# GpSimd's second residual sum replaced by a store of x2 and an accumulating DMA into the output

## The chip, the core and the metric

The kernel runs on one core of a Trainium2 chip. The metric is the device time of one execution in microseconds (us), the median of several runs; a profiled execution, taken apart from the timed ones, gives the trace. Engines are named PE (TensorE's matmuls; PEld are its weight loads), DVE (VectorE), ACT (ScalarE), POOL (GpSimd) and SP (SyncE); a q behind a name (SPq) is the engine's own queue at work, for instance issuing a DMA.

## What is computed

One transformer-like block over 8 sequences of 512 tokens with 128 features, all in float32. The first half is a state-space layer with 16 states, the second half a shared expert and two routed experts. The reference, cut to the parts that matter here:

```python
h = _layernorm(x, axis=-1) * (1 + ca) + sa
x = x + ga * _L0_attn_ref(h, ...)            # the kernel calls this x2
h = _layernorm(x, axis=-1) * (1 + cb) + sb
x = x + gb * _L0_ffn_ref(h, ...)             # x2 plus the scaled output of the experts

# _L0_attn_ref: for every feature and each of 16 states, along the tokens
s = A_t * s + Bx_t ; ssum = s.sum(-1) ; y = C * ssum + D_param * xs
# _L0_ffn_ref: three nets (shared, expert 0, expert 1), 128 -> 512 -> 128, relu between
```

The change concerns the last line only: how x2 and gb * (experts) are added and brought to the output.

## The kernel before

Features lie on the 128 partitions and one sequence of 512 tokens is a tile of 128x512 float32, 256 KB. A first phase (to about 57 us) normalises and projects all sequences. Then comes a loop of stages written out by hand for each engine. In stage i the state-space scans of sequence i run, sequence j = i-1 is mixed and normalised the second time and begins its experts, and sequence f = i-2 ends its experts. Each engine has its own list of steps s = 0 to 15 in a stage and runs it strictly in that order; semaphores alone tie the engines together.

What each engine does in a stage:

- DVE: 16 scans (L745), five of the eight products that feed them (L732), the sum for the next dt (L705), and for sequence j the mixing, `residual1` (L767: writes x2 of sequence j into `x2_two[:, j % 2]`, L776), `normalise2` and `mask_first`.
- ACT: 16 decays (L495), twelve relus of the experts (L557), the second normalisation's steps, and `scale_net` (L560): once the twelve output matmuls of sequence f are done, it writes gb * (experts + bias) into `net_sb` (L564).
- PE: the projections of sequence j and the experts' matmuls (L364 and L373).
- POOL: seven additions of states (`add`, L866, 128x1024 each), three products (`multiply`, L846), `make_u`, `sum_pair`, `mask_second`, and at step 9 `residual2` (L874): out_sb = net_sb + x2 of sequence f (L878).
- SP: issues the DMAs. For each stage eight loads `spread_b` (L211) of the next sequence's B rows, each behind a wait for the product that read the slot before; after the fifth of them `store_out` (L213), which waits for `residual2` and stores `out_sb` (L215); at the end `store_b` (L202).

`out_sb` and `net_sb` are single buffers. `scale_net(f)` waits for `residual2(f-1)`, `residual2(f)` waits until the store of f-1 has landed, and `residual1(j)` waits for `residual2(j-2)` before it writes over x2. Of the last sequence (number 7, LAST) all but the experts is done by 324 us; after that only experts run. Its sum stands on DVE instead of POOL (`last_residual`, L797), its store follows on SP, and SP waits at the end until all eight stores have landed (L241).

Of the kernel before, what the change touches and what calls it, by code (L numbers as in the profile page):

```python
# [8 lines left out]
ALU = mybir.AluOpType  # L9
ACT = mybir.ActivationFunctionType  # L10

BATCH, T, D = 8, 512, 128
# [39 lines left out]
def adaln_kernel(nc, x, xT, cols, conv_rows, wsq, wmod, wlow, w1, w2, ident, b_dram, outT):  # L52
    ctx = ExitStack()
    with ctx:
        def sb(name, shape, dt=FP32):
            return ctx.enter_context(nc.sbuf_tensor(name, shape, dt))

        def sem(name):
            return ctx.enter_context(nc.semaphore(name))
# [20 lines left out]
        b2_gb = sb("b2_gb", [128, BATCH])  # L80
# [41 lines left out]
        x2_two = sb("x2_two", [128, 2, T])  # L122
# [2 lines left out]
        x2_norm = sb("x2_norm", [128, T])  # L125
        h2 = sb("h2", [128, NETS, T])
        g_ring = sb("g_ring", [128, G_RING, T])
        net_sb = sb("net_sb", [128, T])
        out_sb = sb("out_sb", [128, T])

        bank = ctx.enter_context(nc.psum_tensor("bank", [128, 8, 512], FP32))

# [3 lines left out]
        net_out, misc = bank[:, 6, :], bank[:, 7, :]  # L136
# [21 lines left out]
        attn_done, x2_done, cen2_mm, sq2_done = sem("attn_done"), sem("x2_done"), sem("cen2_mm"), sem("sq2_done")  # L158
# [1 line left out]
        xn2_done, h2_done, gate_mm = sem("xn2_done"), sem("h2_done"), sem("gate_mm")  # L160
        first_done, second_done = sem("first_done"), sem("second_done")
        hid_mm, hid_done, net_mm, net_scaled = sem("hid_mm"), sem("hid_done"), sem("net_mm"), sem("net_scaled")
        out_done, stored = sem("out_done"), sem("stored")

        LAST = BATCH - 1

        def seq(tile, b):
            return tile[:, b * T:(b + 1) * T]
# [8 lines left out]
        def wait_bu(eng, i, g):  # L177

            if g in POOL_GROUPS:
                eng.wait_ge(bu_pool, len(POOL_GROUPS) * i + POOL_GROUPS.index(g) + 1)  # L180
            else:
                eng.wait_ge(bu_dve, len(DVE_GROUPS) * i + DVE_GROUPS.index(g) + 1)
# [9 lines left out]
        @block.sync  # L192
        def _(sp):
            x_v = x.rearrange("b (c p) d -> p b c d", p=128)

            def load_x(n):
                first, end = X_LOADS[n]
                sp.dma_start(x_tok[:, first:end], x_v[:, first:end]).then_inc(ld_x[n], 16)

            def store_b(p):  # L200
                sp.wait_ge(b_copied, p + 1)
                sp.dma_start(b_dram[p], b_sb[:]).then_inc(b_stored, 16)  # L202

            def spread_b(p, g):

                if g == 0:
                    sp.wait_ge(b_stored, 16 * (p + 1))
                if p > 0:
                    wait_bu(sp, p - 1, g)
                rows = b_dram[p, PAIR * g:PAIR * g + PAIR, :].partition_broadcast(128)  # L210
                sp.dma_start(b_rep[:, g], rows).then_inc(b_loaded[g], 16)  # L211

            def store_out(f):  # L213
                sp.wait_ge(out_done, f + 1)
                sp.dma_start(outT[:, f * T:(f + 1) * T], out_sb[:]).then_inc(stored, 16)  # L215

            load_x(0)
            sp.dma_start(ident_sb[:], ident).then_inc(ld_ident, 16)
            load_x(1)
            sp.dma_start(wsq_sb[:], wsq).then_inc(ld_wsq, 16)  # L220
            sp.dma_start(conv_rep[:], conv_rows.partition_broadcast(128)).then_inc(ld_conv, 16)
            load_x(2)
            sp.dma_start(wlow_sb[:], wlow).then_inc(ld_wlow, 16)
            load_x(3)
            load_x(4)
            sp.dma_start(w1_sb[:], w1).then_inc(ld_w1, 16)
            sp.dma_start(w2_sb[:], w2).then_inc(ld_w2, 16)
            sp.dma_start(x_res[:], xT).then_inc(ld_xT, 16)
            store_b(0)
            for g in range(GROUPS):  # L230
                spread_b(0, g)
            store_b(1)
            for i in range(BATCH + 2):
                for g in range(GROUPS):
                    if i + 1 < BATCH:
                        spread_b(i + 1, g)
                    if g == 4 and 0 <= i - 2:
                        store_out(i - 2)
                if i + 2 < BATCH:
                    store_b(i + 2)  # L240
            sp.wait_ge(stored, 16 * BATCH)  # L241

        @block.tensor
        def _(pe):
# [185 lines left out]
        def _(act):  # L430
# [128 lines left out]

            def scale_net(f):  # L560
                act.wait_ge(net_mm, TILES * f + TILES)
                if f > 0:
                    act.wait_ge(out_done, f)
                nc.scalar.activation(net_sb[:], net_out, ACT.Identity, bias=b2_gb[:, f:f + 1],  # L564
                                     scale=mod[:, 5, f:f + 1]).then_inc(net_scaled, 1)

            def last_steps():
# [15 lines left out]
            for i in range(BATCH):  # L583
                j, f = i - 1, i - 2
                mix, rest = 0 <= j < BATCH, 0 <= f
                for s in range(STATES):
# [14 lines left out]
                    if rest and s == 7:  # L601
                        scale_net(f)
# [20 lines left out]
        def _(dve):  # L623
# [143 lines left out]
            def residual1(j):  # L767
                dve.wait_ge(o_mm, j + 1)
                nc.vector.scalar_tensor_tensor(misc, misc, mod[:, 2, j:j + 1], seq(zs_all, j),
                                               ALU.mult, ALU.mult).then_inc(attn_done, 1)  # L770
                dve.wait_ge(attn_done, j + 1)
                if j >= 2:
                    dve.wait_ge(out_done, j - 1)
                if j == 0:
                    dve.wait_ge(ld_xT, 16)
                nc.vector.tensor_tensor(x2_two[:, j % 2], misc, seq(x_res, j), ALU.add).then_inc(x2_done, 1)  # L776
# [15 lines left out]
            def last_second():  # L792
                dve.wait_ge(first_done, BATCH)
                dve.wait_ge(hid_mm, TILES * LAST)
                nc.vector.tensor_tensor(h2[:, 2], h2[:, 0], h2[:, 1], ALU.subtract).then_inc(second_done, 1)

            def last_residual():  # L797
                dve.wait_ge(net_scaled, BATCH)
                dve.wait_ge(stored, 16 * LAST)
                nc.vector.tensor_tensor(out_sb[:], net_sb[:], x2_two[:, LAST % 2], ALU.add).then_inc(out_done, 1)  # L800

            for i in range(BATCH + 2):
                j, f = i - 1, i - 2
                mix, scanning = 0 <= j < BATCH, i < BATCH
                for s in range(STATES):
# [22 lines left out]
                    if mix and s == 12:  # L828
                        mask_first(j)
                        if j == LAST:  # L830
                            last_second()
            last_residual()

        @block.gpsimd
        def _(pool):
# [21 lines left out]
            def add(i, g):  # L857
                pool.wait_ge(scan_done, STATES * i + PAIR * g + PAIR)
                if g == 1:
                    if i > 0:  # L860
                        pool.wait_ge(sum_done, i)
                    first = s_ring[:, (GROUPS * i) % S_RING]
                else:
                    pool.wait_ge(added, ADDS * i + g - 1)
                    first = s_acc[:]
                nc.gpsimd.tensor_tensor(s_acc[:], first, s_ring[:, (GROUPS * i + g) % S_RING], ALU.add).then_inc(added, 1)  # L866

            def sum_pair(i):
                pool.wait_ge(added, ADDS * i + ADDS)
                if i > 0:  # L870
                    pool.wait_ge(cs_done, i)
                nc.gpsimd.tensor_tensor(s_sum[:], s_acc[:, 0], s_acc[:, 1], ALU.add).then_inc(sum_done, 1)

            def residual2(f):  # L874
                pool.wait_ge(net_scaled, f + 1)
                if f > 0:
                    pool.wait_ge(stored, 16 * f)
                nc.gpsimd.tensor_tensor(out_sb[:], net_sb[:], x2_two[:, f % 2], ALU.add).then_inc(out_done, 1)  # L878

            def mask_second(j):  # L880
                pool.wait_ge(first_done, j + 1)
                if j > 0:
                    pool.wait_ge(hid_mm, TILES * j)
                nc.gpsimd.tensor_tensor(h2[:, 2], h2[:, 0], h2[:, 1], ALU.subtract).then_inc(second_done, 1)
# [12 lines left out]
            for i in range(BATCH + 1):  # L897
                j, f = i - 1, i - 2
                scanning = i < BATCH
                for s in range(STATES):  # L900
                    if s == 0 and scanning and i > 0:
                        add(i - 1, GROUPS - 1)
                        sum_pair(i - 1)
                    if scanning and s == 1:
                        multiply(i, 3)
                    if s == (9 if i == 0 else 3) and i + 1 < BATCH:
                        make_u(i + 1)
                    if scanning and s in (4, 6, 8, 10, 12, 14):
                        add(i, s // 2 - 1)
                    if scanning and s == 7:  # L910
                        multiply(i, 6)
                    if 0 <= f < LAST and s == 9:
                        residual2(f)
                    if i + 1 < BATCH and s == 11:
                        multiply(i + 1, 0)
                    if 0 <= j < LAST and s == 14:
                        mask_second(j)


# [40 lines left out]
```

## Time and profile before

| what | value |
|---|---|
| time, median of 3 runs | 350.44 us (350.18 to 351.03) |
| the profiled execution: its own time | 352.17 us |
| its span on the core | 350.3 us |
| mean granted TensorE clock in it | 0.903 |
| busy share of the span | PE 77%, DVE 75%, ACT 62%, POOL 65% |

The span runs from the first to the last instruction that the trace shows; 1.87 us of the profiled execution's time lie around it. Busy shares are means over the first phase, eight stages and an end in which DVE and POOL have almost nothing left to do. "a <- b" in a list of waits reads: a stood idle until b was done.

### The profile page before, as it was taken

The page shows a single profiled execution, that of the slowest core. Times are in us where ns is not written, and L with a number is a line of the kernel's source. Part 1 is how long each engine was busy: PE and PEld are TensorE (multiplying, and loading weights), DVE is VectorE, ACT ScalarE, POOL GpSimd, SP SyncE. Part 2 cuts the span into 40 slices and gives each one's busy share as a digit, 9 for nine tenths or more (in the row PEclk, how much of TensorE's full clock was granted, in tenths as well). Part 3 has the DMA queues.
Part 4 walks back from the last instruction along what each step waited for, and adds up shares of the span by engine and source line. Part 5 has one row for each costly group of instructions (what it writes and reads, how often), then busy time and mean ns, then how long its engine had stood idle before and what let it go on. Part 6 is the DMA issues. An engine that isn't in the chain of part 4 may idle for free.

```text
span 350.3 us, 2606 instructions
## 1 busy us (share of the span) xinstructions
PE 270.4 (77%) x584; PEld 109.1 (31%) x584; DVE 263.2 (75%) x352; ACT 218.5 (62%) x349; POOL 228.1 (65%) x118
## 2 busy tenths in 40 slices
PE   3298484400579997998899699979969995999995
PEld 3143230000114332442344244324413441443441
DVE  2867256999998997799989989978996999722000
ACT  1125878657367857877786687678675667435442
POOL 1411150599999989959997997999699867500100
PEclk9999986555569998999999999989996999899999
DMA  7950850674453316350752453153415000000000
GB/s 208 338 229 4 275 204 2 242 245 159 140 181 115 130 60 213 120 177 13 229 188 89 123 211 126 57 213 128 171 37 174 2 0 30 1 0 0 30 2 30
DMA packets 16048, 42.87 MB, mean 122 GB/s; under 512 B 1632, under 2 KB 6112, under 8 KB 15904
## 3 DMA queue, kind: packets, MB, share of 16 engines
q1 hardware_dynamic: 15744, 42.28, 35.6%
q10 hardware_dynamic: 288, 0.42, 0.4%
q8 instruction: 5, 0.08, 0.1%
q14 instruction: 11, 0.09, 0.1%
HBM read 40.34 MB, written 2.36 MB: 122 GB/s over the span
## 4 chain that ended last, share of the span: by engine, by line
PE 58%; ACT 17%; DVE 14%; issue 7%; POOL 2%; DMA 1%; ACTq 0%; DVEq 0%; POOLq 0%
PE bank L364 22%; PE bank L373 19%; DVE s_ring L745 4%; PE bank L349 3%; PE bank L328 3%; ACT bank L495 2%; POOL s_acc L866 2%; ACT g_ring L557 2%; ACT h L549 2%; PE bank L336 2%; PE bank L332 2%; DVE bu_ring L732 2%; ACT net_sb L564 2%; DVE x_norm L782 1%; DVE dt_ring L705 1%
## 5 line engine op out<-in xcount | busy, mean ns | idle before, releaser
L745 DVE TENSOR_TENSOR_SCAN s_ring<-bank,bu_ring 128x512 f32<-128x512 f32 x128 | 152.3, 1214 | 18.1 <-ACT bank L495 17.6
L866 POOL TENSOR_TENSOR s_acc<-s_acc,s_ring 128x1024 f32<-128x1024 f32 x47 | 110.6, 2353 | 18.4 <-DVE s_ring L745 16.9
L557 ACT ACTIVATE g_ring<-bank,cols_sb 128x512 f32<-128x512 f32 x96 | 66.1, 688 | 65.7 <-PE bank L364 65.6
L364 PE MATMUL bank<-h,w_sb 128*128 128x512 f32 x192 | 102.7, 626 | 0.0
L373 PE MATMUL bank<-g_ring,w_sb 128*128 128x512 f32 x192 | 99.4, 602 | 0.0
L495 ACT ACTIVATE bank<-dt_ring,a_neg 128x512 f32<-128x512 f32 x128 | 87.5, 689 | 14.2 <-DVE s_ring L745 13.8
L846 POOL TENSOR_TENSOR bu_ring<-b_rep,u_two 128x1024 f32<-128x1024 f32 x24 | 56.6, 2362 | 0.1
L364 PEld LDWEIGHTS bank<-h,w_sb 128*128 128x128 f32 x192 | 38.2, 199 | 49.2 <-issue 47.7
L373 PEld LDWEIGHTS bank<-g_ring,w_sb 128*128 128x128 f32 x192 | 36.1, 193 | 51.6 <-issue 41.8
L732 DVE TENSOR_TENSOR bu_ring<-b_rep,bank 128x1024 f32<-128x1024 f32 x40 | 48.0, 1200 | 0.0
L866 POOL TENSOR_TENSOR s_acc<-s_ring 128x1024 f32<-128x1024 f32 x8 | 18.9, 2359 | 15.8 <-DVE s_ring L745 15.8
L878 POOL TENSOR_TENSOR out_sb<-net_sb,x_two 128x512 f32<-128x512 f32 x7 | 8.9, 1269 | 27.8 <-ACT net_sb L564 27.8
L349 PE MATMUL bank<-h,gate_rep 128*128 128x512 f32 x16 | 10.4, 739 | 19.4 <-ACT h L549 19.4
L328 PE MATMUL bank<-xs_all,m_c 128*128 128x512 f32 x16 | 9.7, 693 | 18.3 <-DVE dt_ring L705 18.3
L840 POOL TENSOR_TENSOR a_rstd<-a_var,half_neg 128x8 f32<-128x8 f32 (+1 forms) x5 | 7.0, 1403 | 21.9 <-DVE a_var L651 21.9
L855 POOL TENSOR_TENSOR u_two<-dt_ring,xs_all 128x512 f32<-128x512 f32 x8 | 10.2, 1273 | 13.0 <-DVE dt_ring L705 13.0
L800 DVE TENSOR_TENSOR out_sb<-net_sb,x_two 128x512 f32<-128x512 f32 x1 | 0.7, 691 | 23.0 <-ACT net_sb L564 23.0
L438 ACT ACTIVATE zs_all<-bank,mod 128x512 f32<-128x512 f32 x8 | 6.2, 776 | 13.2 <-PE bank L250 13.2
L313 PE MATMUL bank<-xs_all,wsq_sb 128*16 128x512 f32 x14 | 9.7, 787 | 6.0 <-ACT xs_all L452 4.6
L344 PE MATMUL bank<-sq,mean_mat 128*128 128x512 f32 x16 | 9.8, 700 | 4.8 <-ACT sq L533 4.8
L533 ACT ACTIVATE sq<-bank 128x512 f32<-128x512 f32 x8 | 4.8, 598 | 12.9 <-PE bank L336 12.9
L321 PE MATMUL bank<-xs_all,m_dt 128*128 128x512 f32 x14 | 9.3, 749 | 4.2 <-DVE dt_ring L705 4.2
(97 smaller groups left out, 258.3 us busy)
## 6 DMA issues: line engine op xcount, KB each, us to landing
b_rep<-b_dram SPq DMA_DIRECT2D x64, 512.0 KB, 4.5
x_res<-in_xT SPq DMA_DIRECT2D x1, 2048.0 KB, 11.7
outT<-out_sb SPq DMA_DIRECT2D x8, 256.0 KB, 2.1
s_ring<-in_x SPq DMA_DIRECT2D x3, 512.0 KB, 8.7
w_sb<-in_w SPq DMA_DIRECT2D x2, 768.0 KB, 7.4
s_ring<-in_x SPq DMA_DIRECT2D x2, 256.0 KB, 3.8
wmod_sb<-in_wmod ACTq DMA_DIRECT2D x1, 384.0 KB, 4.2
b_dram<-b_sb SPq DMA_DIRECT2D x8, 32.0 KB, 4.1
```

What stands on the lines that cost most here:

```text
L328: nc.tensor.matmul(misc, m_c[:], seq(xs_all, j), start=True, stop=True).then_inc(c_mm, 1)
L344: nc.tensor.matmul(var_bank(j), mean_mat[:], sq2[:], start=True, stop=True).then_inc(var2_mm, 1)
L349: nc.tensor.matmul(misc, gate_rep[:], h2[:, 0], start=True, stop=True).then_inc(gate_mm, 1)
L364: nc.tensor.matmul(hidden_bank(n), w1_sb[:, e, m * 128:(m + 1) * 128], h2[:, e], start=True, stop=True).then_inc(hid_mm, 1)
L373: nc.tensor.matmul(net_out, w2_sb[:, e, m], g_ring[:, n % G_RING], start=(t == 0), stop=(t == TILES - 1)).then_inc(net_mm, 1)
L495: nc.scalar.activation(bank[:, q % A_RING, :], dt_ring[:, i % DT_RING], ACT.Exp, scale=a_neg[:, n:n + 1]).then_inc(decay_done, 1)
L557: nc.scalar.activation(g_ring[:, n % G_RING], hidden_bank(n), ACT.Relu, bias=col("b1", t)).then_inc(hid_done, 1)
L732: nc.vector.tensor_tensor(bu_ring[:, (GROUPS * i + g) % BU_RING], b_rep[:, g], u_ps.unsqueeze(1).to_broadcast([128, PAIR, T]), ALU.mult).t ...
L745: nc.vector.tensor_tensor_scan(s_ring[:, group % S_RING, n % PAIR], bank[:, q % A_RING, :], bu_ring[:, group % BU_RING, n % PAIR], 0.0, AL ...
L846: nc.gpsimd.tensor_tensor(bu_ring[:, (GROUPS * i + g) % BU_RING], b_rep[:, g], u_two[:, i % 2].unsqueeze(1).to_broadcast([128, PAIR, T]), ...
L855: nc.gpsimd.tensor_tensor(u_two[:, p % 2], dt_ring[:, p % DT_RING], seq(xs_all, p), ALU.mult).then_inc(u_done, 1)
L866: nc.gpsimd.tensor_tensor(s_acc[:], first, s_ring[:, (GROUPS * i + g) % S_RING], ALU.add).then_inc(added, 1)
```

## The change

x2 of each sequence is stored to the output from SP as soon as it is there (`store_x2`, in the place of `store_out`, one stage earlier for the same sequence). `net_sb` becomes two buffers, `net_two`, and `out_sb` goes. `residual2` no longer computes: POOL waits for `scale_net` and for the landing of x2's store, and issues a DMA from its own queue that adds `net_two` to the output in DRAM. `last_residual` on DVE goes; POOL issues `residual2(LAST)` behind its loop. `scale_net` waits for the accumulating DMA of two sequences earlier, `residual1` for the landing of the x2 store of two sequences earlier. SP waits at the end for all stores and all accumulating DMAs.

```diff
-        net_sb = sb("net_sb", [128, T])
-        out_sb = sb("out_sb", [128, T])
+        net_two = sb("net_two", [128, 2, T])
...
-            def store_out(f):
-                sp.wait_ge(out_done, f + 1)
-                sp.dma_start(outT[:, f * T:(f + 1) * T], out_sb[:]).then_inc(stored, 16)
+            def store_x2(j):
+
+                sp.wait_ge(x2_done, j + 1)
+                sp.dma_start(outT[:, j * T:(j + 1) * T], x2_two[:, j % 2]).then_inc(x2_stored[j % 2], 16)
...
-                    if g == 4 and 0 <= i - 2:
-                        store_out(i - 2)
+                    if g == 4 and 0 <= i - 1 < BATCH:
+                        store_x2(i - 1)
...
-            sp.wait_ge(stored, 16 * BATCH)
+            for n in range(2):
+                sp.wait_ge(x2_stored[n], 16 * BATCH // 2)
+                sp.wait_ge(stored[n], 16 * BATCH // 2)
...
             def scale_net(f):
                 act.wait_ge(net_mm, TILES * f + TILES)
-                if f > 0:
-                    act.wait_ge(out_done, f)
-                nc.scalar.activation(net_sb[:], net_out, ACT.Identity, bias=b2_gb[:, f:f + 1],
+                if f >= 2:
+                    act.wait_ge(stored[f % 2], 16 * (f // 2))
+                nc.scalar.activation(net_two[:, f % 2], net_out, ACT.Identity, bias=b2_gb[:, f:f + 1],
                                      scale=mod[:, 5, f:f + 1]).then_inc(net_scaled, 1)
...
                 if j >= 2:
-                    dve.wait_ge(out_done, j - 1)
+                    dve.wait_ge(x2_stored[j % 2], 16 * (j // 2))
...
-            def last_residual():
-                dve.wait_ge(net_scaled, BATCH)
-                dve.wait_ge(stored, 16 * LAST)
-                nc.vector.tensor_tensor(out_sb[:], net_sb[:], x2_two[:, LAST % 2], ALU.add).then_inc(out_done, 1)
...
             def residual2(f):
                 pool.wait_ge(net_scaled, f + 1)
-                if f > 0:
-                    pool.wait_ge(stored, 16 * f)
-                nc.gpsimd.tensor_tensor(out_sb[:], net_sb[:], x2_two[:, f % 2], ALU.add).then_inc(out_done, 1)
+                pool.wait_ge(x2_stored[f % 2], 16 * (f // 2 + 1))
+                pool.dma_start(outT[:, f * T:(f + 1) * T], net_two[:, f % 2], accum_op=ALU.add).then_inc(
+                    stored[f % 2], 16)
...
-                    if 0 <= f < LAST and s == 9:
+                    if 0 <= f and s == 9:
                         residual2(f)
...
+            residual2(LAST)
```

## Rows read from the trace of the kernel before

**Rows 1.** The page: span, engines with busy time, share and instructions.

```profile
span 350.3 us, 2606 instructions
PE 270.4 (77%) x584; PEld 109.1 (31%) x584; DVE 263.2 (75%) x352; ACT 218.5 (62%) x349; POOL 228.1 (65%) x118
```

**Rows 2.** Chain that ended last, 209 to 246 us: start, us, what.

```profile
212.91 1.12 PE bank L328 x2
...
225.91 0.77 ACT net_sb L564
...
230.71 1.13 PE bank L349 x2
231.84 3.18 PE bank L364 x4
...
244.99 0.68 DVE dt_ring L705
245.71 0.70 PE bank L328
```

**Rows 3.** Waits from 114 to 300 us: total us, times, longest us.

```profile
ACT g_ring L557 <- PE bank L364: 42.3, 49, 3.3
...
POOL s_acc L866 <- DVE s_ring L745: 16.6, 10, 3.0
DVE s_ring L745 <- ACT bank L495: 13.9, 22, 1.3
...
POOL out_sb L878 <- ACT net_sb L564: 5.1, 6, 1.1
```

**Rows 4.** Two stages in stretches: us, busy time by engine, granted clock, DMA share, GB/s.

```profile
181.56:212.91 31.35, 27.94 (x62) 11.07 (x63) 28.83 (x29) 23.73 (x40) 28.23 (x15) 1.00 0.42 144
212.91:245.71 32.80, 29.40 (x63) 11.69 (x63) 28.84 (x29) 23.90 (x40) 28.64 (x15) 0.95 0.38 137
```

**Rows 5.** POOL in order of time, one stage: start, us, instruction, [idle before].

```profile
218.98 2.35 POOL L866 TENSOR_TENSOR s_acc<-s_acc,s_ring 128x1024 f32<-128x1024 f32 x1 [2.09 <-DVE s_ring L745]
...
226.76 1.27 POOL L878 TENSOR_TENSOR out_sb<-net_sb,x_two 128x512 f32<-128x512 f32 x1 [0.81 <-ACT net_sb L564]
...
230.29 2.36 POOL L846 TENSOR_TENSOR bu_ring<-b_rep,u_two 128x1024 f32<-128x1024 f32 x1
```

**Rows 6.** DVE in order of time, the same stage.

```profile
220.88 0.69 DVE L776 TENSOR_TENSOR x_two<-bank,x_res 128x512 f32<-128x512 f32 x1
...
225.97 1.20 DVE L732 TENSOR_TENSOR bu_ring<-b_rep,bank 128x1024 f32<-128x1024 f32 x1
...
239.13 1.22 DVE L745 TENSOR_TENSOR_SCAN s_ring<-bank,bu_ring 128x512 f32<-128x512 f32 x1
```

**Rows 7.** SP's queue in order of time, the same stage.

```profile
228.06 0.34 SPq L215 DMA_DIRECT2D outT<-out_sb  x1
228.44 1.40 SPq L211 DMA_DIRECT2D b_rep<-b_dram  x3
```

**Rows 8.** In order of time, the end: last x2, last sum on POOL, last instructions.

```profile
312.81 0.69 DVE L776 TENSOR_TENSOR x_two<-bank,x_res 128x512 f32<-128x512 f32 x1
...
326.10 1.27 POOL L878 TENSOR_TENSOR out_sb<-net_sb,x_two 128x512 f32<-128x512 f32 x1 [22.69 <-ACT net_sb L564]
...
346.28 0.78 ACT L564 ACTIVATE net_sb<-bank,b_gb,mod 128x512 f32<-128x512 f32 x1 [1.22 <-PE bank L373]
347.09 0.69 DVE L800 TENSOR_TENSOR out_sb<-net_sb,x_two 128x512 f32<-128x512 f32 x1 [22.99 <-ACT net_sb L564]
347.81 0.33 SPq L215 DMA_DIRECT2D outT<-out_sb  x1
```

**Rows 9.** Page's DMA issues; times to landing of all DMAs of b_dram, then b_rep.

```profile
outT<-out_sb SPq DMA_DIRECT2D x8, 256.0 KB, 2.1
...
DMA to landing us min/median/max: 1.6/4.5/9.7
...
DMA to landing us min/median/max: 3.3/4.5/9.7
```

**Rows 10.** POOL's instructions by form: xcount, busy us, mean ns, idle before.

```profile
L866 POOL TENSOR_TENSOR s_acc<-s_acc,s_ring 128x1024 f32<-128x1024 f32 x47 | 110.6, 2353 | 18.4 <-DVE s_ring L745 16.9
...
L840 POOL TENSOR_TENSOR a_rstd<-a_var,half_neg 128x4 f32<-128x4 f32 x2 | 2.1, 1035 | 7.9 <-DVE a_var L651 7.9
```

More of the change, by code:

```diff
@@ L162, in adaln_kernel @@
         hid_mm, hid_done, net_mm, net_scaled = sem("hid_mm"), sem("hid_done"), sem("net_mm"), sem("net_scaled")
-        out_done, stored = sem("out_done"), sem("stored")
+        x2_stored = [sem(f"x2_stored_{n}") for n in range(2)]
+        stored = [sem(f"stored_{n}") for n in range(2)]
         LAST = BATCH - 1
@@ L831, in _ @@
                             last_second()
-            last_residual()
         @block.gpsimd
```

## Prediction, made before the changed kernel was run

> **What bounds the kernel now.** I read the page first: POOL is busy 65% of the span and DVE 75% [rows 1], but these are means, and the change touches two places with different limits, the stages (114 to 300 us) and the last 4 us. So the stages come next, in stretches from one c_projection to the next. Such a stage lasts 31.35 us at a granted clock of 1.00; POOL is busy 28.23 us of it and DVE 28.83 [rows 4]. Both look nearly full, and it is tempting to say that an instruction less on POOL makes each stage shorter. The waits decide that. In the whole list of waits between 114 and 300 us no engine has POOL or a DMA as its releaser: DVE stands idle for ACT (13.9 us), ACT for PE (42.3 us), and POOL itself is the one that waits, 16.6 us for DVE's scans and 5.1 us for `scale_net` [rows 3]. The chain of one stage says the same: c_projection (212.91), experts, `scale_net` on ACT (225.91), gate (230.71), the first hidden tiles, dt's sum on DVE (244.99), next c_projection (245.71) [rows 2]. Each piece of it is PE, ACT or DVE; POOL is not in it. This stage took 32.80 us instead of 31.35 because the four matmuls at 231.84 needed 3.18 us after PE had stood idle, with a mean granted clock of 0.95 [rows 2, 4]; POOL has no hand in that either.
>
> The end is a single file: `scale_net` of the last sequence ends at 347.06 (346.28 + 0.78), DVE adds from 347.09 for 0.69, SP issues the store at 347.81 [rows 8], and it lands 2.1 us after its issue began [rows 9], so at 349.91; the span ends at 350.3 [rows 1], 0.4 us of closing barrier. From the end of `scale_net` to the landing it is 2.85 us. Nothing hides any of that.
>
> **The change part by part, in the stages.** POOL loses the 1.27 us sum of `residual2` at 226.76 and gets a DMA issue in the same place of its order, behind the same wait for `scale_net` (0.81 us of idle before it) [rows 5]. The added wait, for x2's store, is for something issued a stage earlier, about 30 us before: it is nothing. Queued behind the waiting instruction are the additions and the product `multiply(i+1, 0)` on POOL. Is a longer or a shorter issue felt? That product ran from 230.29 to 232.65 [rows 5], and the scan that first reads it, the first of the next stage, starts at 239.13 [rows 6]: 6.48 us to spare. The additions after it release slots of the state ring that the next stage's scans reuse, the first of them the scan at 239.13 as well, and POOL waits again for DVE early in each stage (2.09 us at 218.98) [rows 5], so that a delay doesn't pile up from stage to stage unless it is more than the stage's idle time, 31.35 - 28.23 = 3.1 us [rows 4]. So an issue of anything up to 1.27 + 3.1 = 4.4 us costs the stages nothing, and one of nothing gains nothing. What is late next if POOL is early: DVE and ACT, which don't look at it.
>
> The price of the issue isn't in this trace, since POOL has issued no DMA. From below: SP's queue takes 0.33 us for the same shape [rows 8]. From above: POOL's longest instruction takes 2.35 us [rows 10]. In the stages all of this lies under 4.4 us, and I put the first seven issues at 0.
>
> The stores move from out_sb to x2 and on SP's queue they are issued earlier: not at 228.06 behind `residual2` but when DVE has written x2, at 220.88 + 0.69 = 221.57 [rows 6, 7]. The three loads that stood behind the store and went out in a burst at 228.44 [rows 7] can go as DVE frees their slots (the last product ends at 227.17 [rows 6]). Nobody waits on a DMA in the stages [rows 3], so this is 0 too. Seven accumulating DMAs read and write 256 KB more of DRAM each, at a DMA share of 0.42 in a stage [rows 4]: 0 likewise. DVE's wait before x2 and ACT's wait before `scale_net` stand on DMAs that were issued nearly a stage earlier at the latest; PE's, ACT's and DVE's instructions up to 346 us stay what they were.
>
> **The change at the end.** Gone are DVE's 0.69 us, two hand-overs of 0.03 us and the store's 2.1 us, the 2.85 us above. In their place stand one hand-over (0.02 to 0.03 us), the issue on POOL and the accumulating DMA. POOL has nothing left to do after 326.10 + 1.27 = 327.37, x2 of the last sequence is written at 312.81 + 0.69 = 313.50 and its store lands some 2 us later [rows 8, 9], so nothing else holds it.
>
> The issue: 0.33 us at the least as on SP, 2.35 us at the most; POOL's smallest arithmetic form, four numbers per partition, already takes 1.04 us [rows 10], and its instruction over the very same tile 1.27 us [rows 5]. I take 1.27, the row nearest in engine and size. The DMA from the end of the issue: a plain store takes 2.1 - 0.33 = 1.77 us from there. This one must also read 256 KB of the output before it writes. At the least the read runs alongside, and it is 1.77 us. At the most the read is a trip as long as the store's, before it: 3.54 us. A middle by streaming: a store of 32 KB lands in 1.6 us (the shortest DMA of b_dram; the loads among them take 3.3 at least) and one of 256 KB in 2.1 [rows 9], so 224 KB cost 0.5 us and 256 KB some 0.57; added to 1.77 that is 2.34 us and leaves no time for the DRAM's answer. I take the middle of the two ends, 2.65 us.
>
> Sum: 0.02 + 1.27 + 2.65 = 3.94 us, less 2.85: +1.09 us. Lower end 0.02 + 0.33 + 1.77 - 2.85 = -0.7 us, upper end 0.02 + 2.35 + 3.54 - 2.85 = +3.1 us.
>
> **Rivals.** First, the tail comes out even: the issue is as cheap as SP's and the read streams along: 0.02 + 0.33 + 2.34 = 2.69 us, -0.2 us, 350.3 us. For it: the hardware moves 256 KB at little more than 0.5 us. Against: even four numbers per partition cost POOL 1.04 us [rows 10], and an issue on POOL has no row that says it is cheaper. The Trainium skill, DMA: Bandwidth & Descriptors, section on the anatomy of a DMA of the GpSimd path, fits such a DMA as about 2.0 us plus bytes by 436 GB/s, which an estimate for 256 KB makes 2.6 us with its issue, hence the same -0.2 us; no run here has shown it, and the fit isn't for an accumulating one.
>
> Second, the tail is long: 2.35 us of issue and a serial read, +3.1 us, 353.5 us. For it: an accumulate has to have the old value before it writes. Against: 16 engines can overlap one row's read with another's write.
>
> Third, faster: POOL does pace the stages after all, by the ring of states, and an issue of 0.33 in place of 1.27 us shortens six stages by 0.94 us each, 5.6 us; with the tail at its lower end 344.1, with the forecast's tail 345.9 us. It decides when an addition on POOL ends after DVE wants its slot, that is when the 6.48 us of room are gone. For it: POOL is busy 28.23 of 31.35 us. Against: no wait on POOL in 186 us.
>
> Fourth, much slower: POOL's issue of 128 rows takes longer than any of its instructions here. Over 4.4 us an issue stretches every stage; at 6 us it would be 6 x 1.6 = 9.6 us in the stages and, in the tail, 6 - 1.27 + 1.09 = 5.8 us, 365.8 us. For it: POOL is the slow engine on every shape that it shares with DVE (1.27 us against 0.69 for the two forms of this very sum) [rows 5, 8]. Against: no row of this trace shows it.
>
> **How the numbers follow.** The profiled execution would go from 352.17 to 353.26 us, of which 1.87 lie around the span and are kept; it is 1.73 us above the median of the runs shown (350.44), and of one stage's slow matmuls I make no account. By the same +1.09 the median goes to 351.53 us. About 0.3% (1.05 us) is what a measurement of this kernel can tell from no change, so slower begins at 351.49 and faster ends at 349.39: the forecast lies on the border.
>
> Forecast (tail longer by 0.4 to 2 us) 0.60, of it 0.33 slower and 0.27 the same; even tail 0.17, all the same but 0.01 faster; long tail 0.14, slower; POOL paces the stages 0.05, faster; long issue 0.04, slower. So slower 0.51, the same 0.43, faster 0.06. The range takes in both bounds of the tail, -0.7 and +3.1 us: 349.7 to 353.5. The two rivals in the stages lie outside, with 0.09.
>
> **What would show it.** In the trace of the changed kernel: the stage's length from c_projection to c_projection (31.35 at full clock) unchanged; still no wait on POOL or a DMA in the stages; more idle or the same on POOL before the first additions; x2's store issued right behind x2 on SP, about 6.5 us earlier in the stage. At the end: `scale_net` ending near 347, POOL's issue with its own length, then the accumulating DMA's time to landing. An issue plus landing of 3.9 us is the forecast, 2.7 the first rival, 5.9 the second. A DVE or ACT wait on POOL in a stage makes the third or fourth right. A `scale_net` that ends elsewhere than near 347 us with PE's idle times unchanged would be the clock, and no part of the sum.

## The result and the profile after

The changed kernel is slower: 353.02 us (median of 18 runs, 351.65 to 354.64) against 351.12 us for the kernel before, run beside it (median of 18, 349.99 to 352.96). The medians differ by 1.90 us; the ratio is 1.0057, 95% interval 1.0039 to 1.0074, so +2.0 us with an interval from 1.4 to 2.6. The forecast was +1.09 us (with a range from -0.7 to +3.1).

The stages are where they were. In stretches from one c_projection to the next (us, busy time of PE, PEld, DVE, ACT, POOL, then granted clock, DMA share, GB/s), the kernel after:

```profile
181.15:212.48 31.33, 27.93 (x62) 11.07 (x62) 28.82 (x29) 23.68 (x40) 27.89 (x15) 1.00 0.48 150
212.48:245.27 32.79, 29.40 (x63) 11.70 (x63) 28.84 (x29) 23.87 (x40) 28.20 (x15) 0.95 0.48 147
```

They answer to [rows 4]: 31.33 and 32.79 us for 31.35 and 32.80, with the same granted clocks. POOL is busy 0.3 to 0.4 us less in a stage, and the DMA share rose from 0.42 to 0.48 and from 0.38 to 0.48; neither shows in the length of the stages. The waits of the stages (114 to 300 us: total us, times, longest):

```profile
ACT g_ring L560 <- PE bank L367: 42.6, 48, 3.3
...
POOL s_acc L863 <- DVE s_ring L748: 17.0, 10, 3.0
DVE s_ring L748 <- ACT bank L498: 12.7, 21, 1.3
...
POOL outT L874 <- ACT net_two L567: 6.5, 6, 1.3
...
DVE s_ring L748 <- POOL s_acc L863: 1.1, 1, 1.1
```

The first four answer to [rows 3]. The last is new, and a warning about inferred releasers: it is a scan at 234.47 (number 14 of its stage), and before the same scan had a gap of 0.98 us put down to ACT. The addition that this scan needs ended at about 225.5; another one merely ended just before the scan. One engine's gap was renamed, none was added.

POOL and SP around the moved step, in order of time (start, us, instruction, [idle before]):

```profile
218.55 2.35 POOL L863 TENSOR_TENSOR s_acc<-s_acc,s_ring 128x1024 f32<-128x1024 f32 x1 [2.21 <-DVE s_ring L748]
...
226.56 0.89 POOL L874 DMA_DIRECT2D outT<-net_two  x1 [1.04 <-ACT net_two L567]
...
229.49 2.64 POOL L843 TENSOR_TENSOR bu_ring<-b_rep,u_two 128x1024 f32<-128x1024 f32 x1
```

```profile
221.17 0.34 SPq L216 DMA_DIRECT2D outT<-x_two  x1
223.41 3.68 SPq L211 DMA_DIRECT2D b_rep<-b_dram  x3
```

Against [rows 5]: an issue of 0.89 us where a sum of 1.27 us was, and the product behind it at 229.49 and no longer 230.29. Little of these 0.8 us is a gain. This execution's stage began 0.43 us earlier (its c_projection at 212.48, before at 212.91), and POOL's records overlap behind the issue. Counted from the c_projection, the product ends after 19.65 us (229.49 + 2.64 - 212.48) where it took 19.74 (230.29 + 2.36 - 212.91): the shorter issue starts later behind `scale_net`, 0.30 us where the sum took 0.08, and POOL is only some 0.1 us ahead. Nobody waits for it in either kernel. Against [rows 7]: the store at 221.17 instead of 228.06, and the three loads spread over 3.68 us instead of a burst of 1.40.

The loss is at the end. The last instructions of the kernel after in order of time, and its DMA issues (KB each, median us from issue to landing), of the whole page and then of the last 30 us alone, in which no other DMA runs beside them:

```profile
345.75 0.78 ACT L567 ACTIVATE net_two<-bank,b_gb,mod 128x512 f32<-128x512 f32 x1 [1.22 <-PE bank L376]
346.83 0.86 POOL L874 DMA_DIRECT2D outT<-net_two  x1 [20.17 <-ACT net_two L567]
```

```profile
outT<-x_two SPq DMA_DIRECT2D x8, 256.0 KB, 2.1
outT<-net_two POOLq DMA_DIRECT2D x8, 256.0 KB, 5.6
```

```profile
outT<-net_two POOLq DMA_DIRECT2D x2, 256.0 KB, 4.3
```

`scale_net` ends at 346.53, 0.5 us earlier than before [rows 8], since the last stage began that much earlier in this execution. POOL's instruction starts 0.30 us later, is 0.86 us long, and its DMA lands 4.2 us after its start, at 351.03; the span ends at 351.7. From the end of `scale_net` to the end of the span it is 5.17 us; before it was 3.24 (347.06 to 350.3). That is +1.93 us, as much as was timed. From the last c_projection to the end of the span, a stretch that holds the whole end, the two executions differ by the same amount: 45.35 us before (304.95 to 350.3), 47.27 after (304.43 to 351.7).

| from the end of scale_net, us | before | after |
|---|---|---|
| until the DMA's issue starts | 0.75 (DVE's sum and two hand-overs) | 0.30 |
| issue to landing | 2.1 (0.33 of it SP's issue) | 4.2 (0.86 of it POOL's issue) |
| landing to the end of the span | 0.39 | 0.67 |

### The profile page after: what moved, and what is told of

It is laid out like the page before. It is cut to its first block, busy times and chain, and to the rows that moved or that the text cites. A ratio compares the mean times of both kernels' runs of the same rounds, so it can differ in the third digit from the quotient of the medians.

```text
span 351.7 us, 2608 instructions
## 1 busy us (share of the span) xinstructions
PE 270.0 (77%) x584; PEld 109.2 (31%) x584; DVE 262.6 (75%) x351; ACT 218.0 (62%) x349; POOL 226.8 (64%) x119
## 4 chain that ended last, share of the span: by engine, by line
PE 43%; issue 20%; ACT 16%; DVE 14%; POOL 3%; DMA 1%; POOLq 0%; ACTq 0%; DVEq 0%
PE bank L367 15%; PE bank L376 13%; DVE s_ring L748 4%; POOL s_acc L863 3%; PE bank L331 2%; ACT bank L498 2%; PE bank L352 2%; ACT g_ring L560 2%; DVE bu_ring L735 2%; PE bank L339 1%; PE bank L335 1%; ACT h L552 1%; DVE x_norm L785 1%; DVE dt_ring L708 1%; ACT net_two L567 1%
## 5 line engine op out<-in xcount | busy, mean ns | idle before, releaser
L863 POOL TENSOR_TENSOR s_acc<-s_acc,s_ring 128x1024 f32<-128x1024 f32 x47 | 113.8, 2420 | 18.8 <-DVE s_ring L748 17.3
L843 POOL TENSOR_TENSOR bu_ring<-b_rep,u_two 128x1024 f32<-128x1024 f32 x24 | 58.0, 2419 | 0.1
L874 POOL DMA_DIRECT2D outT<-net_two x8 | 7.2, 903 | 49.5 <-ACT net_two L567 49.5
L785 DVE TENSOR_TENSOR x_norm<-bank,rstd_sb 128x512 f32<-128x512 f32 x8 | 5.5, 688 | 8.1 <-ACT rstd_sb L544 8.1
```

What stands on the lines that cost most here:

```text
L843: nc.gpsimd.tensor_tensor(bu_ring[:, (GROUPS * i + g) % BU_RING], b_rep[:, g], u_two[:, i % 2].unsqueeze(1).to_broadcast([128, PAIR, T]), ...
```

## The experiments

The first four ran beside the kernel before, to find the place and the cause of the loss.

**The last sequence as before.** The changed kernel, but sequence 7 gets DVE's sum and SP's store again.

```diff
+            def last_residual():
+                dve.wait_ge(net_scaled, BATCH)
+                nc.vector.tensor_tensor(out_sb[:], net_two[:, LAST % 2], x2_two[:, LAST % 2], ALU.add).then_inc(out_done, 1)
...
+            sp.wait_ge(out_done, 1)
+            sp.dma_start(outT[:, LAST * T:(LAST + 1) * T], out_sb[:]).then_inc(last_stored, 16)
...
-            residual2(LAST)
```

> The changed kernel, but the last sequence leaves as before: sum on DVE, store from SP, no accumulating DMA for it; the other seven sequences keep theirs. Theory 'tail' (all of the +1.9 us comes from the exit of the last sequence): the time is that of the kernel before, ratio 1.000 within 0.002, and from the end of the last scale_net to the end of the span it is 3.2 us again instead of 5.2. Rival 'stages' (POOL's issues, the extra DMA traffic or the moved stores cost something in the stages): it stays 0.7 us or more above the kernel before.

Measured: 351.49 us against 351.52, ratio 0.9993 (0.9974 to 1.0012). Its tail, in order of time:

```profile
347.17 0.78 ACT L573 ACTIVATE net_two<-bank,b_gb,mod 128x512 f32<-128x512 f32 x1 [1.22 <-PE bank L382]
...
348.70 0.34 SPq L245 DMA_DIRECT2D outT<-out_sb  x1
```

`scale_net` ends at 347.95, the span at 351.3, 3.35 us. Seven accumulating DMAs, each on its way for 4.1 to 5.9 us, and seven moved stores cost nothing that can be measured together (the interval reaches from -0.9 to +0.4 us). The rival 'stages' (0.7 us or more) lies outside the interval.

**Only the last sequence changed.** The kernel before, with x2's store and the accumulating DMA for sequence 7 alone.

```diff
+                    if g == 5 and i - 1 == LAST:
+                        sp.wait_ge(x2_done, BATCH)
+                        sp.dma_start(outT[:, LAST * T:BATCH * T], x2_two[:, LAST % 2]).then_inc(x2_stored, 16)
...
+            pool.wait_ge(x2_stored, 16)
+            pool.wait_ge(stored, 16 * LAST)
+            pool.wait_ge(net_scaled, BATCH)
+            pool.dma_start(outT[:, LAST * T:BATCH * T], net_sb[:], accum_op=ALU.add).then_inc(added_out, 16)
```

> The kernel before, and only the last sequence goes out by x2's store and an accumulating DMA from POOL. Theory 'tail': the whole loss is back, +1.9 us (ratio 1.0055, 1.003 to 1.008), 5.2 us from the end of scale_net to the end of the span, although this is the only DMA that POOL issues. Rival 'stages': +0.9 us or less. If the first DMA from POOL's queue costs extra, the issue or the landing is longer than the 0.86 and 4.2 us of the changed kernel's last one.

Measured: 353.20 us against 351.52, ratio 1.0042 (1.0018 to 1.0066), so +1.5 us (0.6 to 2.3). The tail, in order of time:

```profile
344.23 0.78 ACT L569 ACTIVATE net_sb<-bank,b_gb,mod 128x512 f32<-128x512 f32 x1 [1.22 <-PE bank L378]
345.67 1.06 POOL L920 DMA_DIRECT2D outT<-net_sb  x1 [20.34 <-ACT net_sb L569]
```

Its DMA issues (KB, us from issue to landing):

```profile
outT<-net_sb POOLq DMA_DIRECT2D x1, 256.0 KB, 4.3
```

From 345.01 to the span's end at 350.4 it is 5.39 us. The loss is back with this one DMA; the interval of the time alone would still admit the rival's 0.9 us or less, the tail does not. The issue starts 0.66 us after `scale_net` instead of 0.30 and takes 1.06 us instead of 0.86. It is the first that POOL issues, and the first one of the changed kernel (at 131.1 us) also took 1.06; but that one started 0.32 us after its `scale_net`, so being the first does not explain the 0.66, and no run tells what does.

**Plain stores from POOL.** The changed kernel without `accum_op`: the addition is left out, everything else stays, the queue too.

```diff
-                pool.dma_start(outT[:, f * T:(f + 1) * T], net_two[:, f % 2], accum_op=ALU.add).then_inc(
+                pool.dma_start(outT[:, f * T:(f + 1) * T], net_two[:, f % 2]).then_inc(
```

> The changed kernel with plain stores from POOL's queue in place of the accumulating ones: the addition is left out, the output is overwritten by the experts' part. Theory 'queue' (any DMA that POOL issues is this slow): landing 4.2 us after the start of the last issue, time still +1.9 us. Rival 'accumulate' (the old value has to be read first): landing some 2.6 to 2.9 us, time +0.3 to +0.6 us over the kernel before.

Measured: 351.68 us against 351.52, ratio 0.9998 (0.9983 to 1.0013). Its last instructions in order of time:

```profile
345.12 0.78 ACT L567 ACTIVATE net_two<-bank,b_gb,mod 128x512 f32<-128x512 f32 x1 [1.22 <-PE bank L376]
346.20 0.54 POOL L874 DMA_DIRECT2D outT<-net_two  x1 [20.47 <-ACT net_two L567]
```

The DMA issue of its last 20 us:

```profile
outT<-net_two POOLq DMA_DIRECT2D x1, 256.0 KB, 2.3
```

The tail is 3.2 us again (345.90 to 349.1), and from the last c_projection to the end it is 45.30 us, in the two kernels ahead of this one 45.46 and 47.49. 'Queue' falls: a store from POOL lands 2.3 us after its issue starts, SP's takes 2.1. It is the accumulating that takes 4.2, and it makes POOL's issue longer as well, 0.86 us for 0.54. The DMA records from 330 us on show where the time sits. First the kernel after and the one with plain stores (windows of 22 us), then the kernel before with SP's store (21 us):

```profile
DMA packets 145, 0.28 MB, mean 13 GB/s; under 512 B 16, under 2 KB 16, under 8 KB 144
...
q0 software_dynamic: 144, 0.26, 9.2%
```

```profile
DMA packets 81, 0.28 MB, mean 13 GB/s; under 512 B 16, under 2 KB 16, under 8 KB 80
...
q0 software_dynamic: 80, 0.26, 3.1%
```

```profile
q1 hardware_dynamic: 144, 0.26, 3.3%
```

The same 0.26 MB hold the 16 DMA engines 9.2% of 22 us (2.0 us) when they are added, and 3.1% (0.7 us) when they are only stored. The plain store from POOL also has fewer packets, 80 for 144, but SP's plain store has 144 as well and holds the engines for 3.3% of 21 us, 0.7 us: it is not the number of packets.

**One eighth of the bytes.** The changed kernel, the last DMA adding 64 of the 512 columns (the rest of the last sequence's experts is left out).

```diff
+                n = T if f < LAST else T // 8
+                pool.dma_start(outT[:, f * T:f * T + n], net_two[:, f % 2, 0:n], accum_op=ALU.add).then_inc(
```

> The changed kernel, whose last accumulating DMA moves only 64 of the 512 columns (32 KB instead of 256 KB; the rest of the last sequence's experts is left out of the output). If the landing is a fixed price, it stays at 3.7 us or more; if it goes by bytes, at a read and a write of 0.5 us each for the 224 KB, it falls from 4.2 to about 3.2 us. The issue on POOL keeps its 0.86 us if it goes by rows (128 either way).

Measured, in one execution: an issue of 0.86 us, and landing after 2.3 us, which neither line expected. Its DMA issues:

```profile
outT<-net_two POOLq DMA_DIRECT2D x1, 32.0 KB, 2.3
```

So most of the price goes by bytes: 1.9 us for 224 KB, where a plain store from SP paid 0.5 [rows 9]. Whether a fixed part is left is not shown, since no plain store of 32 KB from POOL was run. By SP's 0.5 us for 224 KB it would land in about 1.8 us (an estimate), so up to some 0.5 us could be fixed, 0.32 of it the longer issue. The issue keeps its 0.86 us with an eighth of the bytes in the same 128 rows.

**Two sizes between.** Sequence 6 with 128 KB, sequence 7 with 64 KB (the rest of their experts is left out).

```diff
+                n = {LAST - 1: T // 2, LAST: T // 4}.get(f, T)
+                pool.dma_start(outT[:, f * T:f * T + n], net_two[:, f % 2, 0:n], accum_op=ALU.add).then_inc(
```

> The changed kernel; the accumulating DMA of sequence 6 moves 256 of the 512 columns (128 KB), that of sequence 7 128 columns (64 KB); the rest of the experts of these two is left out of the output. Both run with no other DMA beside them. If the landing goes by bytes, on the line through 2.3 us at 32 KB and 4.2 us at 256 KB (0.85 us for every 100 KB), they land in 3.1 and 2.6 us. If it is a step (short rows cheap, long rows dear), one of them sits at 2.3 or at 4.2 us.

The DMA issues of the two stretches in which they run, sequence 6 and then sequence 7:

```profile
outT<-net_two POOLq DMA_DIRECT2D x1, 128.0 KB, 3.0
```

```profile
outT<-net_two POOLq DMA_DIRECT2D x1, 64.0 KB, 2.5
```

32, 64, 128 and 256 KB land in 2.3, 2.5, 3.0 and 4.2 us: close to a line of some 0.85 us for 100 KB, no step. The sizes below 256 KB were taken in one execution each.

**Adding into SBUF.** The last DMA adds to `x2_two` and not to the output (the last sequence's experts are left out of the output).

```diff
+                to = outT[:, f * T:(f + 1) * T] if f < LAST else x2_two[:, f % 2]
+                pool.dma_start(to, net_two[:, f % 2], accum_op=ALU.add).then_inc(
```

> The changed kernel, but the last accumulating DMA adds to x2_two in SBUF and not to the output in DRAM (the last sequence's experts are left out of the output). Theory 'reading DRAM': without that read it lands in about 2.3 us. Rival 'the addition itself is slow in the DMA engines': it lands in 3.7 us or more, as into DRAM.

The DMA issues of sequence 6 (into DRAM) and of sequence 7 (into SBUF) in that kernel:

```profile
outT<-net_two POOLq DMA_DIRECT2D x1, 256.0 KB, 4.1
```

```profile
x_two<-net_two POOLq DMA_DIRECT2D x1, 256.0 KB, 3.3
```

Between the two theories: 3.3 us, beside 4.1 for the DMA of sequence 6 into DRAM in the same execution. In this one execution about 0.8 of the 1.8 us that an accumulate adds to a plain store's 2.3 goes with the DRAM target; the other 1.0 us, 0.3 of it the longer issue, stays with the SBUF target too. A plain store from POOL into SBUF was not run beside it, and what in the DMA engines takes these is not shown.

**More work for POOL.** To test the room that put the stages at 0, the kernel before did its `residual2` three and five times (extra results unused), 2.54 and 5.08 us more on POOL in each of six stages.

```diff
+                for k in range(2):    # 4 in the second kernel
+                    nc.gpsimd.tensor_tensor(idle_sb[:, k], net_sb[:], x2_two[:, f % 2], ALU.add)
                 nc.gpsimd.tensor_tensor(out_sb[:], net_sb[:], x2_two[:, f % 2], ALU.add).then_inc(out_done, 1)
```

> The kernel before with every residual2 on POOL done three times (2.54 us more for POOL in each of six stages, results of the extra two unused). The prediction's room (3.1 us of idle in a stage, 6.5 us before the product is read) says: no change, ratio 1.000 within 0.003. Rival 'POOL paces the stages': 6 x 2.54 = 15 us more.

> The kernel before with every residual2 on POOL done five times (5.08 us more in each of six stages), beyond the 3.1 us of idle in a stage. By the prediction's room each stage grows by 5.08 - 3.1 = 2 us once the 6.5 us of head start are used up, 6 to 12 us in all, with DVE then waiting for POOL. Rival 'POOL is out of the picture': no change. Rival 'POOL paces the stages': 30 us more.

Three times: 351.60 us against 351.12, ratio 1.002 (1.0002 to 1.0037). That is inside the 0.003 that was said, though not quite no change; in the trace the stages at full clock are 31.35 us as before, and the waits of the stages have no row with POOL as releaser, so the 0.7 us could not be placed. Five times: 356.57 us, ratio 1.0157 (1.0128 to 1.0187), +5.5 us. Its waits from 114 to 310 us:

```profile
DVE bank L763 <- POOL s_sum L873: 7.4, 4, 2.4
DVE s_ring L746 <- POOL bu_ring L847: 2.9, 3, 1.9
```

Now POOL is a releaser, and the size is near what the room says: six stages by (5.08 - 3.1) us are 11.9, less the 6.5 us of head start that are used up first, 5.4. That it meets the timed +5.5 so closely is partly luck: in the profiled execution the stretch from the second to the last c_projection grew by 4.1 us (187.54 to 191.64), and the sum takes six stages of 31.35 us, which they are not. 'POOL paces the stages' (+15 and +30 us) has fallen. The product that the prediction named is the first to be late:

```profile
175.30 1.22 DVE L746 TENSOR_TENSOR_SCAN s_ring<-bank,bu_ring 128x512 f32<-128x512 f32 x1 [0.19 <-POOL bu_ring L847]
```

But most of the waiting, 7.4 us, is that of `combine` for the sum of states, which the prediction did not look at.

**What the stages do hang on.** If the chain of [rows 2] is right, `scale_net` on ACT, which stands in it, is worth something where POOL's sum is not. So in the kernel before `scale_net` of the stages went behind `modulate2` (with `residual2` at step 13 to match), apart from that DVE took the last sequence's scaling and sum in one instruction on PSUM, and then both.

```diff
-                    if rest and s == 7:
-                        scale_net(f)
...
                         modulate2(j)
+                    if rest and s == 10:
+                        scale_net(f)
...
-                    if 0 <= f < LAST and s == 9:
+                    if 0 <= f < LAST and s == 13:
```

```diff
+                nc.vector.tensor_scalar(x2b_sb[:], x2, b2_gb[:, LAST:LAST + 1], None, ALU.add).then_inc(x2b_done, 1)
...
-                nc.vector.tensor_tensor(out_sb[:], net_sb[:], x2_two[:, LAST % 2], ALU.add).then_inc(out_done, 1)
+                dve.wait_ge(net_mm, TILES * BATCH)
+                nc.vector.scalar_tensor_tensor(out_sb[:], net_out, mod[:, 5, LAST:LAST + 1], x2b_sb[:],
+                                               ALU.mult, ALU.add).then_inc(out_done, 1)
```

> The kernel before; scale_net of the stages stands behind modulate2 on ACT (step 10) and not between square2 and rstd2 (step 7), residual2 on POOL at step 13. Theory 'the stage is paced by the chain PE, ACT, DVE in which scale_net stands': each of six stages loses 0.77 us, -4.6 us in all (ratio 0.987; 0.984 to 0.994 if something else is next late). Rival 'POOL or DVE is the bound of the stage': no change, since the work of every engine stays the same.

> The kernel before; for the last sequence x2 + gb*bias is formed on DVE while it is idle, and one DVE instruction reads the experts from PSUM, scales and adds, so that scale_net (0.78 us on ACT) leaves the tail. Theory 'the tail is a single file': -0.8 us, ratio 0.9977 (0.996 to 0.999). Rival: the DVE instruction on PSUM is longer by what ACT saved; no change.

> Both of the two edits before (fused last sum, scale_net behind modulate2) on the kernel before: if they are independent, the sum of the two, -5.4 us, ratio 0.985.

| kernel | us | kernel before, us | ratio (95%) |
|---|---|---|---|
| scale_net behind modulate2 | 345.79 | 351.24 | 0.9826 (0.9784 to 0.9869) |
| last scaling and sum fused | 350.40 | 351.24 | 0.9979 (0.9951 to 1.0007) |
| both | 346.00 | 351.24 | 0.9831 (0.9790 to 0.9871) |

The same instructions on ACT in another order take 1.7% off, 6.1 us: here the chain is felt. (`residual2` moved on POOL too, and was not moved alone; no engine waited for it before, [rows 3].) The stretches from one c_projection to the next tell how; first the kernel with `scale_net` behind `modulate2`, then the kernel before (the same columns as above):

```profile
117.61:148.39 30.78, 27.94 (x62) 11.08 (x62) 28.74 (x29) 23.78 (x40) 28.02 (x14) 1.00 0.31 106
...
209.95:240.73 30.78, 27.94 (x63) 11.08 (x63) 28.74 (x29) 23.77 (x40) 28.20 (x15) 1.00 0.45 154
240.73:272.75 32.02, 28.38 (x59) 11.84 (x59) 28.62 (x28) 21.76 (x36) 28.34 (x15) 0.89 0.36 132
```

```profile
117.41:150.21 32.80, 29.40 (x63) 11.70 (x63) 28.84 (x29) 23.91 (x40) 29.19 (x15) 0.95 0.40 139
...
245.71:278.59 32.88, 28.67 (x59) 11.91 (x60) 29.00 (x28) 21.77 (x36) 28.27 (x14) 0.90 0.28 96
```

A stage at full clock is 30.78 us where it was 31.35 [rows 4]: 0.57 us less, not the whole 0.77, and POOL and DVE are as busy in it as before. Of the five full stages one is long now and three were (32.80, 32.80 and 32.88 us, granted clock 0.95, 0.95 and 0.90). The first and the fourth stage no longer have the slow matmuls behind the gate (1.72 us for four instead of 3.25 and 3.18 as in [rows 2]); PE stands idle ahead of the gate for 13.9 us in six stages where it was 17.3 (first the new order, then the kernel before):

```profile
PE bank L349 <- ACT h L549: 13.9, 6, 3.0
```

```profile
PE bank L349 <- ACT h L549: 17.3, 6, 3.5
```

So between these two executions about half of the 6.6 us from 117 us to the last c_projection is the shorter chain, and the rest is two stages in which the clock stayed up. How many stages are long differs between executions, though. Of the ten traces with the old order on ACT (all but the one with five sums on POOL) five have three long stages and five have two, and against those five the gain is 4.1 to 4.6 us, most of it the shorter chain. With the new order none of the first four full stages is long in either kernel that has it; with the old order one or two are, in each of the ten. That PE's shorter idle keeps the clock up fits this, but no run tests it alone.

The fused end takes 0.77 us from its start to the store's issue (344.50 to 345.27) where `scale_net`, a hand-over and the sum took 1.53 (346.28 to 347.81 [rows 8]), but the interval of its time reaches to no change, and on top of the other edit it could not be told from nothing in the times. In the traces it can: from the last c_projection to the end it is 44.63 and 44.67 us with it, 45.35 without (the kernel before, and the one with `scale_net` moved). The first edit, alone or with the second, beats both kernels of this case.

## Why the prediction was right, and where its sizes were off

**The stages at 0: right.** It stood on two readings, that no engine waits for POOL or a DMA there [rows 3] and that POOL's order leaves 3.1 us of idle and 6.5 us of head start [rows 4 to 6]. Seven accumulating DMAs in the stages cost nothing measurable (0.9993), and POOL became a releaser only when it was loaded with 5 us a stage. The second test is the stronger one, since the change itself put POOL's work forward by only 0.1 us in a stage. That POOL is 90% busy in a stage said nothing about it.

**The tail as a single file: right**, with what was added there felt in full: +1.93 us in the trace, +2.0 timed.

**The terms of the tail: two too small, one too large.** The hand-over was put at 0.02 us and was 0.30 (0.66 in the kernel that changes the last sequence only). It was taken from DVE's sum, which starts 0.03 us after `scale_net`; POOL's own sum already starts 0.08 after it (226.76 behind 225.91 + 0.77 [rows 2, 5]), and POOL's DMA about 0.3 or more in every run. The issue was put at 1.27 us and was 0.86. The time from the end of the issue to landing was put at 2.65 us and was 4.2 - 0.86 = 3.34. That is the step that failed in size: I let the old value's read cost between nothing and one more trip, and took the middle, but what adds up is a rate. Each 100 KB that is added takes 0.85 us, about four times a plain store's 0.22 (0.5 us for 224 KB), so that the upper end, 3.54, was the better value. The end of the span, 0.67 us after the landing instead of 0.39, was held constant and wasn't; with plain stores from POOL it was 0.6 too, with the single accumulating DMA of the last sequence 0.43, so what it goes with stays open. Together: 0.30 + 4.2 = 4.5 us for the forecast's 3.94, and 0.28 more at the end. Two errors worked against each other: the issue came out 0.41 us cheaper, the other three terms 1.25 us dearer, 0.84 us in all. The measured 1.9 to 2.0 us lies at the upper edge of the forecast's own 0.4 to 2 us.

**The rivals.** The even tail is what the plain store from POOL did (0.9998): 2.3 us from issue to landing. The Trainium skill, DMA: Bandwidth & Descriptors, section on the anatomy of a DMA of the GpSimd path, gives 2.6 us as an estimate, worked out ahead; the plain store agrees to 0.3 us, and the accumulating one, 4.2 us, is 1.6 us above it. The long tail (5.9 us from `scale_net` to landing) was nearer in its landing than the forecast, too long in its issue. That POOL paces the stages, or that its issue is longer than 4.4 us, is refuted by the rows above.

## What to carry to other kernels

An addition that a DMA takes off an engine is worth what the waits say about that engine, not its busy share: here POOL was 90% busy in a stage and nobody waited for it. At the end of a kernel, where nothing hides a landing, an accumulating DMA pays for its bytes, here about four times what a plain store does; let a compute engine add the last tile and store it plainly, and keep the accumulating DMA for tiles whose landing has a stage to spare. Before loading or relieving an engine, look for the step that stands in the chain: the same `scale_net`, moved behind a step that is needed sooner, gave 5 to 6 us, while 2.54 us more on POOL in each stage cost at most 1.3.

## What the runs showed of the hardware

- An accumulating float32 DMA from POOL's queue into DRAM, alone on the DMA engines, lands 2.3, 2.5, 3.0 and 4.2 us after its issue starts for 32, 64, 128 and 256 KB in 128 rows (the last 4.1 to 4.3 over the runs); a plain one from the same queue takes 2.3 us for 256 KB, one that adds into SBUF 3.3 us.
- Beside the loads of the stages the same 256 KB took up to 6.0 us; the median of all eight, two of them alone on the DMA engines, was 5.6.
- POOL is held by the issue alone, 0.86 to 0.89 us (0.54 to 0.59 for a plain store), the same for 32 KB as for 256 KB in 128 rows; the first issue of an execution takes 1.06 us (0.75 for a plain store).
- A DMA that POOL issues begins about 0.30 us after the end of the ACT instruction that it waits for (0.66 in one run), a compute instruction of POOL in the same place 0.08 us.
